# Longer weight runs, an early mix of kernel 0, and chunk 7's split moved ahead of the weights' split, in a dynamic 1x1 convolution

## The edit

The host lays the weights out so that each of the eight transfers reads one run of 4 KB per partition in place of four of 1 KB; views of the tile follow. On TensorE the product of kernel 0 of block 1 stands ahead of that block's row sums, and `block_top(1)` one kernel later; two idle matmuls go. On VectorE `kdiag` stands ahead of the first mix of block 0. For the second image (b = 0 in the loop) ScalarE's `weight_hi` moves from step (5, 2) to (6, 0), behind the x_hi of chunk 7, and VectorE's `weight_lo` from (5, 3) to (6, 1), behind the x_lo of chunk 7; statistics of three later chunks each move one place.

```diff
-        w = sb("weight", [P, CT, KERNELS, CT, P])
+        w = sb("weight", [P, CT, 2, KERNELS, HALF * P])
...
             for j in range(2 * CT):
-                o, tiles = j // 2, slice(j % 2 * HALF, (j % 2 + 1) * HALF)
-                sp.dma_start(w[:, o, :, tiles], wt[:, o, :, tiles]).then_inc(weight_in[j], 16)
+                sp.dma_start(w[:, j // 2, j % 2], wt[:, j // 2, j % 2]).then_inc(weight_in[j], 16)
...
-                at = ({"guess": (3, 3), "exp": (4, 2), "mix": (4, 2), "split": (5, 2)} if b == 0 else
+                at = ({"guess": (3, 3), "exp": (4, 2), "mix": (4, 2), "split": (6, 0)} if b == 0 else
...
             dve.wait_ge(weight_in[0], 16)
-            step(first_mix(0, 0, front))
-            after(1)
+            after()
             norm_scale(0)
             dve.wait_ge(params_in, 16)
             nc.vector.tensor_tensor(kdiag[:, :, :], p_("ident").unsqueeze(1).to_broadcast([P, KERNELS, P]),
                                     ez[:, KN].unsqueeze(2).to_broadcast([P, KERNELS, P]),
                                     ALU.mult).then_inc(kdiag_ready, 1)
-            after()
+            step(first_mix(0, 0, front))
+            after(1)
             norm_bias(0)
+            after()
             step(first_mix(0, 1, front))
...
-                            (3, 2): near + 6, (5, 2): far, (6, 2): far + 1, (6, 3): far + 2}
+                            (3, 2): near + 6, (6, 2): far, (6, 3): far + 1}
                 else:
...
+                    if b == 1:
+                        when[(0, 0)] = near + 2
...
-                       "att": (4, 3), "mix": [(4, 3), (5, 0), (5, 1)], "split": (5, 3)} if b == 0 else
+                       "att": (4, 3), "mix": [(4, 3), (5, 0), (5, 1)], "split": (6, 1)} if b == 0 else
...
-            keep_awake(14)
+            keep_awake(12)
             block_top(0)
-            block_row(1)
 
             pe.wait_ge(kdiag_ready, 1)
             pe.wait_ge(weight_in[2], 16)
             pe.wait_ge(weight_in[3], 16)
             for k in range(KERNELS):
-                ins = nc.tensor.matmul(mix_p[:, :], kdiag[:, k], w[:, 1, k].rearrange("p t c -> p (t c)"),
+                ins = nc.tensor.matmul(mix_p[:, :].rearrange("p (h c) -> p h c", h=2), kdiag[:, k], w[:, 1, :, k],
                                        start=(k == 0), stop=(k == KERNELS - 1))
-                if k == 1:
+                if k == 0:
+                    block_row(1)
+                if k == 2:
                     block_top(1)
...
-    wt = np.asarray(L0_conv_weight).reshape(KERNELS, CT, P, CT, P)
-    wt = np.ascontiguousarray(wt.transpose(4, 1, 0, 3, 2))
+    wt = np.asarray(L0_conv_weight).reshape(KERNELS, CT, P, 2, CT // 2, P)
+    wt = np.ascontiguousarray(wt.transpose(5, 1, 3, 0, 4, 2)).reshape(P, CT, 2, KERNELS, CT // 2 * P)
```

More of the change, by code:

```diff
@@ L166, in mixed, with kernel_part, mixed_part, halves_of @@
             return mix_p[:, :].rearrange("p (t c) -> p t c", t=CT) if o == 1 else mix[:, o]
+        def kernel_part(o, k, tiles):
+            return w[:, o, :, k] if tiles == whole else w[:, o, tiles.start // HALF, k]
+        def mixed_part(o, tiles):
+            if tiles == whole:
+                return mix[:, o].rearrange("p (h t) c -> p h (t c)", h=2)
+            return mix[:, o, tiles].rearrange("p t c -> p (t c)")
+        def halves_of(k):
+            return w[:, :, :, k].rearrange("p o h c -> p (o h) c")
+        def mixed_halves():
+            return mix[:, :].rearrange("p o (h t) c -> p (o h) (t c)", h=2)
         def flat(tile):
@@ L357, in absolute_sum @@
                     act.wait_ge(abs_done, j)
-                nc.scalar.activation(unused[:, 0:KERNELS * n].rearrange("p (k c) -> p k c", k=KERNELS),
-                                     w[:, o, :, tiles].rearrange("p k t c -> p k (t c)"), ACT.Abs,
+                nc.scalar.activation(unused[:, 0:KERNELS * n],
+                                     w[:, o, tiles.start // HALF:tiles.stop // HALF].rearrange("p h k c -> p (h k c)"), ACT.Abs,
                                      accum_out=wsum[:, o, j - ABS_OF[o][0]:j - ABS_OF[o][0] + 1]).then_inc(abs_done, 1)
@@ L373, in first_mix0 @@
                 act.wait_ge(weight_in[2 * o + 1], 16)
-                nc.scalar.activation(mix[:, o, tiles], w[:, o, 0, tiles], ACT.Copy,
+                nc.scalar.activation(mixed_part(o, tiles), kernel_part(o, 0, tiles), ACT.Copy,
                                      scale=ez[:, 0:1]).then_inc(first_mix0_ready, 1)
@@ L389, in first_mix @@
                 act.wait_ge(wlo_ready, CT * (b - 1) + 1)
-                nc.scalar.activation(mix[:, :].rearrange("p o t c -> p o (t c)"),
-                                     w[:, :, 0].rearrange("p o t c -> p o (t c)"), ACT.Copy,
+                nc.scalar.activation(mixed_halves(), halves_of(0), ACT.Copy,
                                      scale=ez[:, 0:1]).then_inc(mix0_ready, 1)
@@ L635, in first_mix @@
                 if k == 0:
-                    return nc.vector.tensor_scalar(mix[:, o, tiles], w[:, o, 0, tiles], ez[:, 0:1], None, ALU.mult)
-                return nc.vector.scalar_tensor_tensor(out=mix[:, o, tiles], in0=w[:, o, k, tiles],
-                                                      scalar=ez[:, k:k + 1], in1=mix[:, o, tiles],
+                    return nc.vector.tensor_scalar(mixed_part(o, tiles), kernel_part(o, 0, tiles), ez[:, 0:1], None, ALU.mult)
+                return nc.vector.scalar_tensor_tensor(out=mixed_part(o, tiles), in0=kernel_part(o, k, tiles),
+                                                      scalar=ez[:, k:k + 1], in1=mixed_part(o, tiles),
                                                       op0=ALU.mult, op1=ALU.add)
@@ L652, in mix_kernel @@
                     after()
[L653 to L656, removed]
+                ins = nc.vector.scalar_tensor_tensor(out=mixed_halves(), in0=halves_of(k), scalar=ez[:, k:k + 1],
+                                                     in1=mixed_halves(),
                                                      op0=ALU.mult, op1=ALU.add)
@@ L710, in _ @@
                                     ALU.mult).then_inc(kdiag_ready, 1)
+            step(first_mix(0, 0, front))
+            after(1)
+            norm_bias(0)
             after()
-            norm_bias(0)
             step(first_mix(0, 1, front))
```

## The program it belongs to

```python
x = x + _L0_conv_ref(_gn(x), ...)          # x: (32, 512, 56, 56) f32; _gn: 32 groups of 16 channels
...
pooled = jnp.mean(x, axis=(2, 3))          # of the normalized x
h = relu(((pooled @ fc_w.T) - abn_m) * (abn_g / jnp.sqrt(abn_v + EPS)) + abn_b)
ch_att = sigmoid(h @ ch_w.T + ch_b)
fl_att = sigmoid(h @ fl_w.T + fl_b)
kn_att = softmax(h @ kn_w.T + kn_b, axis=1)
agg_w = jnp.einsum('bk,koc->boc', kn_att, weight)      # weight: (4, 512, 512)
y = jnp.einsum('bchw,boc->bohw', x * ch_att[:, :, None, None], agg_w)
y = y * fl_att[:, :, None, None]
inv = bn_g / jnp.sqrt(bn_v + EPS)
y = (y - bn_m[None, :, None, None]) * inv[None, :, None, None] + bn_b[None, :, None, None]
```

## The kernel as it stood

| what | value |
|---|---|
| time, median of 3 runs | 306.46 us (306.09 to 306.69) |
| the profiled execution | 306.97 us, its slowest core's span 305.2 us |
| TensorE matmuls (PE) | 271.4 us busy, 89% of the span |
| ScalarE (ACT) / VectorE (DVE) / GpSimd (POOL) | 222.7 / 213.6 / 169.3 us busy |
| weight transfers | 8 of 512 KB, median 12.1 us from issue to landing |
| granted clock of TensorE, each core | 0.999 to 1.0 |

### Profiler output for the unedited kernel

One profiled execution on the slowest core, in us unless ns is written; L12 is line 12 of the kernel. 1 busy time (PEld: TensorE's weight loads), 2 busy tenths in 40 slices (PEclk: granted clock), 3 DMA queues, 4 the chain that ended last, 5 costly groups with the idle time before them and its releaser, 6 DMA issues.

```text
span 305.2 us, 4105 instructions; the slowest of 8 cores (303.4 to 305.2 us)
## 1 busy us (share of the span) xinstructions
PE 271.4 (89%) x1472; PEld 143.1 (47%) x1472; DVE 213.6 (70%) x341; ACT 222.7 (73%) x311; POOL 169.3 (55%) x124
## 2 busy tenths in 40 slices
PE   0005699999999979999999999999999999999996
PEld 0003455555555535555555555555555555555554
DVE  2788785899988999975999869647798332222202
ACT  1001887899689399888795999778995998777730
POOL 0200000099857858864469787656399776565440
DMA  7999999817556767766643573811312333333314
GB/s 175 310 328 312 273 312 295 286 73 262 158 152 216 232 240 241 243 242 241 208 155 120 198 247 81 318 58 66 120 37 85 120 120 122 120 121 122 121 71 172
DMA packets 33045, 56.26 MB, mean 184 GB/s; under 512 B 1280, under 2 KB 31488, under 8 KB 33024
## 3 DMA queue, kind: packets, MB, share of 16 engines
q1 hardware_dynamic: 33024, 55.99, 56.0%
HBM read 30.29 MB, written 25.69 MB: 183 GB/s over the span
## 4 chain that ended last, share of the span: by engine, by line
PE 66%; DVE 9%; ACT 9%; SPq 7%; DMA 4%; issue 4%; ACTq 0%; DVEq 0%
PE product L978 10%; PE product L983 10%; PE product L987 9%; PE product L963 9%; PE product L962 9%; PE product L964 9%; DMA weight<-wt 4%; SPq L275 3%; ACT y L330 3%; SPq L281 3%; ACT x_norm L311 3%; DVE x_lo L679 3%; DVE mixed_weight L653 2%; PE product L1007 2%; PE product L1038 1%
## 5 line engine op out<-in xcount | busy, mean ns | idle before, releaser
L902 POOL TENSOR_TENSOR x_ring<-x_ring,y 128x448 f32<-128x448 f32 x108 | 166.1, 1557 | 102.2 <-ACT y L330 101.9
L330 ACT ACTIVATE y<-product,out_bias,out_scale 128x448 f32<-128x448 f32 x108 | 77.0, 717 | 23.8 <-PE product L964 16.3
L679 DVE TENSOR_TENSOR x_lo<-x_norm,x_hi 128x1792 f16<-128x1792 f32 x27 | 60.9, 2254 | 44.3 <-ACT x_hi L321 44.3
L311 ACT ACTIVATE x_norm<-x_ring,norm_bias,norm_scale 128x448 f32<-128x448 f32 x108 | 80.6, 752 | 0.0
L963 PE MATMUL product<-x_lo,w_hi 128*128 128x448 f16 x200 | 70.5, 352 | 0.0
L964 PE MATMUL product<-x_hi,w_lo 128*128 128x448 f16 x200 | 70.5, 352 | 0.0
L962 PE MATMUL product<-x_hi,w_hi 128*128 128x448 f16 x200 | 70.5, 352 | 0.0
L479 DVE BATCH_NORM_STATS2 chunk_stats<-x_ring 128x6 f32<-128x448 f32 x84 | 45.4, 610 | 1.8 <-DMA x_ring<-x 1.7
L321 ACT ACTIVATE x_hi<-x_norm 128x1792 f16<-128x1792 f32 x26 | 44.1, 1697 | 0.8
L978 PE MATMUL product<-x_hi,w_hi 128*128 128x448 f16 x200 | 41.9, 353 | 1.8 <-ACT x_hi L321 1.8
L983 PE MATMUL product<-x_hi,w_lo 128*128 128x448 f16 x200 | 41.9, 352 | 0.0
(11 more groups left out here) (122 smaller groups left out, 206.1 us busy)
## 6 DMA issues: line engine op xcount, KB each, us to landing
out<-x_ring SPq DMA_DIRECT2D x27, 896.0 KB, 4.3
x_ring<-x SPq DMA_DIRECT2D x21, 896.0 KB, 6.1
x_ring<-x SPq DMA_DIRECT2D x11, 448.0 KB, 10.7
weight<-wt SPq DMA_DIRECT2D x8, 512.0 KB, 12.1
x_ring<-x SPq DMA_DIRECT2D x6, 224.0 KB, 12.3
out<-x_ring SPq DMA_DIRECT2D x3, 224.0 KB, 2.0
params<-par SPq DMA_DIRECT2D x1, 326.0 KB, 13.8
out<-x_ring SPq DMA_DIRECT2D x2, 112.0 KB, 1.7
```

The lines of the kernel that those rows point to most:

```text
L311: ins = nc.scalar.activation(xn[:, f % 2, t], ring(f)[:, t], ACT.Identity, bias=nbias[:, b % 2, t:t + 1], scale=nscale[:, b % 2, t:t + 1])
L330: nc.scalar.activation(y[:, f % 2, t], acc[k % BANKS][:, 0:COLS], ACT.Identity, bias=obias[:, t:t + 1], scale=oscale[:, f // CHUNKS % 2, t ...
L679: nc.vector.tensor_tensor(lo_of(f), norm_of(f), hi_of(f), ALU.subtract).then_inc(lo_ready, 1)
L902: nc.gpsimd.tensor_tensor(ring(f)[:, t], ring(f)[:, t], y[:, f % 2, t], ALU.add).then_inc(add_done, 1)
```

## Expected

TensorE was taken to set the time from about 40 us to the end. Gains of 1.4 us at chunk 7 and 0.9 us at the start made 2.3 us, 306.46 to 304.2 us, range 303.0 to 305.5.

## Timing with the edit

Run time went up by 9.9%.

The changed kernel took 336.82 us (median of six runs, 336.04 to 338.59), the kernel before 307.0 us beside it; the ratio is 1.0993, 95% interval 1.0954 to 1.1033. That ratio leaves out slow runs, in which one die fell behind the other or the time stood over 1.5% above the kernel's fastest, two of the six of the kernel before (334.14 and 335.16 us) among them. The forecast was 304.2 us. In each of the eight executions of the changed kernel whose cores were read, four or more of the eight cores ran at a mean granted clock of 0.90 to 0.91; the others, at 0.989 or more, have spans of 304.6 to 308.7 us.

A forecast was written before the change was run, and what follows sets the result against it.

The forecast's parts named there:

- TensorE's rest of 1.85 us for chunk 7's x_hi goes: Chunk 7: x_hi comes near 101.5 us, ahead of ScalarE's wait for the mixed weight, so the whole 1.85 us goes.
- A new wait for w_lo costs 0.4 us: Chunk 7: w_lo, now behind x_lo on VectorE, comes near 111.4 us, wanted at 110.7; 0.4 us charged, leaving 1.4 gained.
- A rest costs its own length: TensorE at chunk 7: implicit, holes counted only as time, 1.85 us removed and 0.4 us charged, no clock term.
- The forecast's own rival: Chunk 7: slowed w_lo 2.5 us behind TensorE's demand, nothing gained at the start, about 307.1 us; chance of slower 0.04.
- The start gains 0.9 us: Start: kernel 0 mixed inside TensorE's 1.15 us wait, products about 1.1 us earlier, some 0.2 us taken back: 0.9 gained.

The follow-up runs named there:

- the start alone: The changed kernel (4 KB runs, early mix of kernel 0, kdiag) with chunk 7's order put back as before: 307.45 us, ratio 1.0029.
- chunk 7's order alone: The kernel before with only x_hi and x_lo put ahead of w_hi and w_lo at chunk 7, statistics moved: 336.97 us, median of four.

## Review

### Why the prediction was wrong

**The main cause.** The change puts the making of w_lo for the second image on VectorE under GpSimd's adds; the four instructions take 6.25 us, TensorE rests 2.9 us for them at chunk 7, and behind this rest the granted clock falls to 0.81 from about 123 to 282 us on most cores, which costs some 27 us. With the move of chunk 7's x_hi and x_lo ahead of w_hi and w_lo alone the kernel took 336.97 us (median of four, one of them 310.1); with the whole change and the rest filled by products of zeros, w_lo still 6.26 us, it took 307.62 us at clock 1.0. The runs show that this rest brings the fall in most executions; how it does so stays open.

- *TensorE's rest of 1.85 us for chunk 7's x_hi goes*: right. x_hi of chunk 7 was made at 99.55 us, before at 108.76, and chunk 7's products began without a wait.
- *A new wait for w_lo costs 0.4 us*: this is the step that failed first; the wait measured 2.9 us. The forecast priced the four w_lo at 3.59 us, read from the kernel before, while it charged x_lo its slow 2.95 us, which held. (By its own two times, 111.4 us for w_lo and 110.7 us for TensorE, the wait would have been 0.7 us.) But the 3.59 us had been measured with a single add of GpSimd's, 1.14 us, beside them: ScalarE had waited 4.80 us for the mixed weight and evacuated no products meanwhile, so GpSimd, which adds the evacuated products to x, had little to do. With x_hi moved ahead ScalarE evacuates on, and GpSimd adds without a gap from 95.15 to 113.06 us. One w_lo takes 1.62 us beside adds and 0.74 us alone; with chunk 6's adds held until w_lo was made, the four took 3.60 us and the rest was 0.3 us. This fits the Trainium skill, "SBUF — State Buffer", section "Who interferes with whom": a VectorE instruction with two inputs in SBUF contends with a GpSimd instruction that reads SBUF, and w_lo has two.
- *A rest costs its own length*: this is the step that failed by most. The forecast has no term for TensorE's clock and gives no reason for that; the clock had read 1.0 on every core before, also behind the rest of 1.85 us. Up to chunk 8 the loss is 3.0 us on the slowest core; the other 27.3 us of 30.3 us lie behind it, at 11.03 us for a chunk in place of 9.1.
- *The forecast's own rival*, w_lo slowed by GpSimd, 2.5 us behind TensorE's demand, and 307.1 us, named the rest, its maker and nearly its size (2.9 us); the forecast gave a slower kernel a chance of 0.04. Its time is near the cores that kept their clock (spans of 304.6 to 308.7 us, before 303.4 to 305.2), and misses the kernel's by 30 us, for the same lack of the clock.
- *The start gains 0.9 us*: too much. It was read on the slowest core before, whose start was the longest: it stood 1.15 us for the sums of block 1 where core 3, for one, stood 0.37 us, and took 13.81 us from the end of the statistics (TensorE's first idle matmul) to the first product, against 12.31 to 13.29 us on the seven others. With the start alone changed it took 12.04 to 12.36 us, so 12.89 fell to 12.18 us as a mean of the cores; chunk 2 then began 22.68 us behind the first product in place of 22.50. That is about 0.5 us. It did not show in the time: 307.45 us with the start alone, ratio 1.0029 (0.9993 to 1.0064). In the profiled executions the statistics ended at 25.9 to 26.8 us before and at 26.2 to 27.4 us with the start alone, a spread between cores as large as the gain, and the slowest core sets the time.

### What to carry to other kernels

A duration is taken from a row only after asking what the neighbouring engine did meanwhile: an instruction that was fast because GpSimd happened to have little to do is slow once the change lets GpSimd run. A new rest of TensorE is priced with the clock that may follow it, and the chance of it belongs in the range: here 2.9 us of rest on all eight cores cost 27 us more. Where such a rest can't be avoided, filling it with harmless matmuls is a cheap trial; and what a start gains is read on all cores, not on the slowest alone.

### What the runs showed of the hardware that was not expected

- Behind the rest the granted clock took a level of 0.81, which is neither 1.2 nor 2.4 GHz. Matmuls went on without a gap, and it came back to 1.0 between 280 and 283 us on every core that had fallen. The Trainium skill, "TensorE: Matmul & The Clock Gate", section "Part 1: The HAM clock gate (the "warmup" mystery)", names a peak-current limiter at 13/16 of the clock for a whole die while three or more of its cores run dense matmuls. The level agrees (13/16 is 0.8125). The rest differs, and the measurement decides: eight cores ran dense matmuls at 1.0 in the kernel before; cores 0 and 1 never fell to 0.81 (means 0.989 and 0.994) beside 2 and 3 of their die, which did; and the clock returned while the load went on.
- The cores that kept their clock came in pairs (0 and 1, 2 and 3, 6 and 7 in different executions).
- The half clock right behind the rest is not what leads to 0.81: cores 2, 4 and 6 of the profiled execution show 1.00 from 112 to 116 us and 0.81 from 121 to 124 us on, while cores 0 and 1 show 0.50 and 0.63 there and no 0.81 later.
- A longer rest did less: with GpSimd's adds of chunk 6 held, TensorE of one core alone stood 4.04 us near 145 us, and half clock until about 152 us followed, then 1.0 to the end.
- Still open is why 1.85 us in one piece left the clock at 1.0 in most executions while 2.9 us in three pieces did not, why 4.04 us on one core did not bring 0.81, and why one execution with chunk 7's order alone was spared (310.1 us). No run varied the length of the rest, or the number of cores that rest, by itself.
